# A selective-scan kernel: TensorE's and ScalarE's queues reordered, the carried columns made by a maximum on VectorE

### What is the reference?

```python
def _stage(x, i, ...):                       # i = 0, 1; E, N, R, K = 256, 16, 8, 4
    xn = leaky_relu(batch_norm(x), 0.01)
    u = xn.transpose(0, 2, 3, 1).reshape(B, L, C)     # 4 x 4096 x 128
    un = layer_norm(u) * ln_gamma[i] + ln_beta[i]
    xm, z = split(un @ W_in[i])
    xm = silu(causal_depthwise_conv(xm, conv_w[i], K) + conv_b[i])
    dbl = xm @ W_xp[i]
    dt = softplus(dbl[..., :R] @ W_dt[i] + b_dt[i])
    Bm, Cm = dbl[..., R:R + N], dbl[..., R + N:]
    dA = exp(dt[..., None] * -exp(A_log[i]))
    dBx = dt[..., None] * Bm[:, :, None, :] * xm[..., None]
    h = dA_t * h + dBx_t ; y = einsum('ben,bn->be', h, C_t)      # scan over L
    y = (y + Dp[i] * xm) * silu(z)
    return u + y @ W_out[i]
x = _stage(_stage(x, 0), 1) + x
t = t + attention(layer_norm(t))             # t: x as tokens
t = t + top2_of_8_experts(layer_norm(t))
```

### Which lines change?

Three things. The tables move: TensorE turns the rows of B and C at step 1, and both halves of the turn back are at step 10, gated together at 11; within a step the gathers now come ahead of convolution, gate and step size, and the turn back and projection behind them. The two `prep` banks are swapped for most side jobs, with their waits. On ScalarE the decay that goes to PSUM is queued right behind the decays that go to SBUF, ahead of the side jobs of the step; the square moves from step 12 to 13; two of the scaling operations move into the visit to the other function tables; the small history copy goes from VectorE to ScalarE. On VectorE the carried columns are made by `tensor_reduce` with `max` over an axis of one element instead of `tensor_copy`.

```diff
@@ -31,13 +31,14 @@
 BC_GROUP, BC_SLOTS, BC_COPIES = 2, 4, 16
 DECAYS_AHEAD, PRODUCT_AHEAD = 4, 2
 
-PE_AT = dict(dbl=0, conv=((0, 0, 0), (1, 0, 1), (1, 0, 2), (2, 0, 3), (2, 1, 0), (3, 1, 1), (3, 1, 2), (4, 1, 3)),
-             gate=5, step=6, turn_x=8, turn_rows=9, back=(10, 10), out=12, centre=12, var=14, first_sums=3)
-ACT_AT = dict(rows=0, sums=2, visit=5, turned=9, leaky=10, square=12, spread=13, rstd=14,
+PE_AT = dict(dbl=0, turn_rows=1, conv=((1, 0, 0), (1, 0, 1), (2, 0, 2), (2, 0, 3), (3, 1, 0), (3, 1, 1), (4, 1, 2), (4, 1, 3)),
+             gate=5, step=6, turn_x=9, back=10, out=12, centre=12, var=14, first_sums=3)
+ACT_AT = dict(rows=0, turned_rows=1, sums=2, visit=5, leaky=9, turned_x=9, history=12, square=13, spread=13, rstd=14,
               scaled=((0, 6, 0), (0, 6, 1), (1, 6, 2), (1, 6, 3), (1, 7, 0), (2, 7, 1), (3, 7, 2), (3, 7, 3), (3, 8, 0),
-                      (4, 8, 1), (4, 8, 2), (4, 8, 3), (10, 14, 0), (10, 14, 1), (11, 14, 2), (11, 14, 3), (11, 15, 0),
-                      (12, 15, 1), (12, 15, 2), (13, 15, 3), (15, 3, 0), (15, 3, 1), (15, 3, 2), (15, 3, 3)))
-DVE_AT = dict(step_x=8, gated=(11, 12), residual=13, statistics=14, normed=15)
+                      (4, 8, 1), (10, 14, 0), (10, 14, 1), (11, 14, 2), (11, 14, 3), (11, 15, 0),
+                      (12, 15, 1), (12, 15, 2), (13, 15, 3), (15, 3, 0), (15, 3, 1), (15, 3, 2), (15, 3, 3)),
+              visit_scaled=((8, 2), (8, 3)))
+DVE_AT = dict(step_x=8, gated=11, residual=13, statistics=14, normed=15)
 ...
 
         def conv_bank(t, h):
-            return ring[h] if t in FIRST else y_bank[h] if t in SECOND else prep[h]
+            return ring[h] if t in FIRST else y_bank[h] if t in SECOND else prep[1 - h]
 
         def z_bank(t, h):
-            return (ring[2], dtx_bank)[h] if t in FIRST else prep[h]
 ...
                         pe.wait_ge(S["y_done"], OPEN + (t - 3) * HALVES)
-                        pe.wait_ge(S["brow_ready"], OPEN + t - 1)
+                        pe.wait_ge(S["dtx_copied"], OPEN + (t - 1) * 2)
 ...
-                def turn_rows(t):
+                def turn_rows(t, end):
 
                     if t in FIRST:
                         pe.wait_ge(S["zs_ready0"], OPEN + t + 1)
                     else:
-                        pe.wait_ge(S["dtx_copied"], OPEN + t * 2 + 1)
+                        pe.wait_ge(S["normed_ready"], OPEN + min(t + 2, end))
+                        pe.wait_ge(S["y_done"], OPEN + max(t - 2, 0) * HALVES)
                     pe.wait_ge(S["rows_ready"], OPEN + t + 1)
 ...
                     pe.wait_ge(S["sums_copied"], OPEN + t * HALVES + h + 1)
-                    if h == 0:
-                        if has2:
-                            pe.wait_ge(S["dtx_copied"], OPEN + (t + 3) * 2)
-                        else:
-                            pe.wait_ge(S["resid_done"], OPEN + t)
-                    elif has2:
-                        pe.wait_ge(S["brow_ready"], OPEN + t + 3)
+                    if has2:
+                        pe.wait_ge(S["dtx_copied"], OPEN + (t + 2) * 2 + h + 1)
+                    elif h == 0:
+                        pe.wait_ge(S["resid_done"], OPEN + t)
                     else:
                         pe.wait_ge(S["y_done"], OPEN + t * HALVES)
 ...
                             turn_back(*nxt, 0)
                         if has1 and m == AT["dbl"]:
                             dbl(t + 1, end)
-                        if has1 and m == AT["step"]:
-                            step(t + 1, 0)
-                            step(t + 1, 1)
                         if has1 and m == AT["turn_rows"]:
-                            turn_rows(t + 1)
-                        if q and m == AT["back"][0]:
-                            back(t - 1, 0, has1)
-                        if q and m == AT["out"]:
-                            project(t - 1)
+                            turn_rows(t + 1, end)
                         for at, h, k in AT["conv"]:
                             if has2 and m == at and h == 0:
                                 conv(t + 2, h, k)
                         if turn:
                             turn_back(*nxt, 1)
-                        for at, h, k in AT["conv"]:
-                            if has2 and m == at and h == 1:
-                                conv(t + 2, h, k)
-                        if has1 and m == AT["gate"]:
-                            gate(t + 1, 0, has2)
-                            gate(t + 1, 1, has2)
-                        if has1 and m == AT["turn_x"]:
-                            turn_x(t + 1, 0)
-                            turn_x(t + 1, 1)
                         if q and m < 2:
                             gather(t - 1, N - 2 + m)
                         if m == AT["first_sums"]:
@@ -584,8 +565,23 @@
                                 gather(t, n)
                         if m >= AT["first_sums"]:
                             gather(t, m - 2)
-                        if q and m == AT["back"][1]:
+                        for at, h, k in AT["conv"]:
+                            if has2 and m == at and h == 1:
+                                conv(t + 2, h, k)
+                        if has1 and m == AT["gate"]:
+                            gate(t + 1, 0, has2)
+                            gate(t + 1, 1, has2)
+                        if has1 and m == AT["step"]:
+                            step(t + 1, 0)
+                            step(t + 1, 1)
+                        if has1 and m == AT["turn_x"]:
+                            turn_x(t + 1, 0)
+                            turn_x(t + 1, 1)
+                        if q and m == AT["back"]:
+                            back(t - 1, 0, has1)
                             back(t - 1, 1, has1)
+                        if q and m == AT["out"]:
+                            project(t - 1)
                         if has3 and m == AT["centre"]:
                             centre(t + 3)
                         if has3 and m == AT["var"]:
 ...
+                def history(t):
+
+                    if t % NJ == 0:
+                        act.wait_ge(S["conv_ready1"], OPEN + max(t - 1, 0))
+                        act.mul(un[:, 0:HIST], ones[:, 0:HIST],
+                                neg_beta[:, stage_of(t):stage_of(t) + 1]).then_inc(S["history_ready"], 1)
+                    elif t % 2 == 0:
+                        act.wait_ge(S["normed_ready"], OPEN + t)
+                        act.wait_ge(S["conv_ready1"], OPEN + t - 1)
+                        act.copy(un[:, 0:HIST], un[:, 2 * CH:2 * CH + HIST]).then_inc(S["history_ready"], 1)
+
 ...
                         nxt = (t, m + 1) if m + 1 < N else (t + 1, 0)
                         if ahead[0] < end:
                             decays(*ahead)
+                        if nxt[1] not in TURNED and nxt[0] < end:
+                            half_decay(*nxt)
                         if has1 and m == AT["rows"]:
                             rows(t + 1)
+                        if has1 and m == AT["turned_rows"]:
+                            turned_rows(t + 1)
                         if q and m == AT["sums"]:
                             copy_sums(t - 1)
+                        for at, n, b in AT["scaled"]:
+                            of = t if at < n else t + 1
+                            if m == at and of < end:
+                                scale(of, n, b)
                         if has1 and m == AT["visit"]:
                             act.preload_act_table_set(SILU_TABLES)
                             if has2:
                                 for h in range(HALVES):
                                     silu_x(t + 2, h)
+                            for n, b in AT["visit_scaled"]:
+                                scale(t, n, b)
                             for h in range(HALVES):
                                 silu_z(t + 1, h)
                             soft_visit(t + 1)
-                        if has1 and m == AT["turned"]:
+                        elif m == AT["visit"]:
+                            for n, b in AT["visit_scaled"]:
+                                scale(t, n, b)
+                        if has3 and m == AT["leaky"]:
+                            leaky(t + 3)
+                        if has1 and m == AT["turned_x"]:
                             for i in range(2):
                                 turned_x(t + 1, i)
-                            turned_rows(t + 1)
-                        if has3 and m == AT["leaky"]:
-                            leaky(t + 3)
+                        if has3 and m == AT["history"]:
+                            history(t + 3)
+                        if has1 and m == AT["spread"]:
+                            spread(t + 1)
                         if has3 and m == AT["square"]:
                             square(t + 3)
-                        if has1 and m == AT["spread"]:
-                            spread(t + 1)
```

(38 more changed lines are left out.)

### Where does the old version spend its time?

How to read it: one execution, slowest core, us unless ns; L and a number is a source line. 1 busy time by engine, 2 the same in 40 slices (tenths; PEclk the granted TensorE clock), 3 DMA queues, 4 the chain that set the end, 5 groups by cost and what they waited for, 6 DMA issues and landing times. The chain is left out here.

```text
span 3120.7 us, 35463 instructions; the slowest of 8 cores (3112.2 to 3120.7 us)
## 1 busy us (share of the span) xinstructions
PE 2336.6 (75%) x10537; PEld 1450.0 (46%) x10537; DVE 2451.2 (79%) x2651; ACT 1975.5 (63%) x3462; POOL 2017.7 (65%) x1074
## 2 busy tenths in 40 slices
PE   4677677776777777777777777767677776799999
PEld 2445455454544454454444544553445445433332
DVE  3888889888898888898888988992988899543334
ACT  2766667676776667766677766753767676455541
POOL 0777778777787877787777877881878688500000
PEclk9888888888988889888998889877888888899999
DMA  4655555555555555555555555641755455000000
GB/s 129 165 124 122 120 123 137 132 119 123 123 139 127 125 117 136 132 125 129 118 135 134 122 119 124 146 112 33 174 131 124 116 135 120 19 1 0 0 1 14
DMA packets 80126, 337.52 MB, mean 108 GB/s; under 512 B 10664, under 2 KB 12864, under 8 KB 58944
## 3 DMA queue, kind: packets, MB, share of 16 engines
q1 hardware_dynamic: 79936, 335.26, 45.8%
HBM read 292.24 MB, written 42.99 MB: 107 GB/s over the span
## 5 line engine op out<-in xcount | busy, mean ns | idle before, releaser
L1061 POOL TENSOR_TENSOR hc<-work,bc_ring 128x1024 f32<-128x1024 f32 x640 | 1509.7, 2359 | 532.4 <-DVE work L920 476.1
L920 DVE TENSOR_TENSOR_SCAN work<-work,kept,bank 128x512 f32<-128x512 f32 x770 | 967.3, 1262 | 66.3 <-PE bank L501 44.3
L516 PE MATMUL bank<-ident,hc 128*128 128x128 f32 x5120 | 739.3, 295 | 32.2 <-POOL hc L1061 31.9
L516 PEld LDWEIGHTS bank<-ident,hc 128*128 128x128 f32 x5120 | 663.3, 155 | 211.7 <-issue 169.0
L739 ACT ACTIVATE work<-dt_s,A_s 128x512 f32<-128x512 f32 x880 | 592.8, 709 | 8.9 <-DVE kept L927 8.4
L920 DVE TENSOR_TENSOR_SCAN work<-bank,kept,bp 128x512 f32<-128x512 f32 x350 | 444.0, 1269 | 183.0 <-ACT bank L749 183.0
L1051 POOL TENSOR_TENSOR bp<-dtx,bc_ring 128x512 f32<-128x512 f32 x400 | 509.6, 1274 | 98.3 <-DMA bc_ring<-bc_rows_dram 97.3
L501 PE MATMUL bank<-ident,scaled 128*128 128x128 f32 x1920 | 306.0, 293 | 302.6 <-DVE work L920 220.8
L501 PEld LDWEIGHTS bank<-ident,scaled 128*128 128x128 f32 x1920 | 230.0, 149 | 418.9 <-issue 234.5
L724 ACT ACTIVATE scaled<-dtx_T,B_T 128x256 f32<-128x256 f32 x960 | 422.0, 495 | 0.0
L749 ACT ACTIVATE bank<-dt_s,A_s 128x512 f32<-128x512 f32 x400 | 272.8, 682 | 129.7 <-DVE work L920 128.0
(11 more groups left out here) (195 smaller groups left out, 2524.7 us busy)
## 6 DMA issues: line engine op xcount, KB each, us to landing
bc_ring<-bc_rows_dram SPq DMA_DIRECT2D x160, 1024.0 KB, 7.6
bc_ring<-bc_rows_dram SPq DMA_DIRECT2D x80, 768.0 KB, 6.5
bc_rows_dram<-xp_rows SPq DMA_DIRECT2D x40, 1024.0 KB, 7.8
bc_ring<-bc_rows_dram SPq DMA_DIRECT2D x80, 512.0 KB, 5.0
XS<-in_x_dram SPq DMA_DIRECT2D x32, 256.0 KB, 7.3
work<-in_x_dram SPq DMA_DIRECT2D x2, 2048.0 KB, 18.9
XO<-in_x_dram SPq DMA_DIRECT2D x1, 2048.0 KB, 9.2
bc_ring<-in_x_dram SPq DMA_DIRECT2D x1, 2048.0 KB, 27.5
```

What stands on the lines that cost most here:

```text
L516: last = mm(y_bank[h][:, b * P:(b + 1) * P], hc[:, g % HRING, h, b * P:(b + 1) * P], ident[:, :], is_transpose=True, start=n == 0 and b == ...
L920: dve.tensor_tensor_scan(slot, decay, update, kept[:, k:k + 1] if t % NJ else zero_c, ALU.mult, ALU.add).then_inc(S["scan_done"], 1)
L1061: TT(hc[:, g % HRING, :, :], work[:, g % WRING, :, :], spread_row(t, c_row(n)).rearrange("p (o c) -> p o c", o=1).to_broadcast([P, HALVES, ...
```

### What were the times without the change?

| | us |
|---|---|
| median of 3 runs (lowest, highest) | 3164.67 (3118.96, 3214.94) |
| profiled execution, its time | 3122.5 |
| its span | 3120.7 |
| VectorE busy | 2451.2 (79%) |
| TensorE busy | 2336.6 (75%) |
| GpSimd busy | 2017.7 (65%) |
| ScalarE busy | 1975.5 (63%) |

### What was predicted before the run?

VectorE was taken to set the pace: 7.4 us (copies) and 3 us (ring) per chunk, cut to 7.3 for GpSimd; forty chunks take about 290 us off 3122.5, giving 2830 us, range 2730 to 2950.

### What happened to the run time?

Change in run time: -14.6%.

The change took the kernel from about 3120 to 2679 us: the ratio of the times is 0.854, 95% interval 0.843 to 0.864. The profiled execution took 2679.6 us (2677.8 us span).

A forecast was written before the change was run, and what follows sets the result against it.

The forecast's parts named there:

- ring of waits: TensorE waits for gated halves, ScalarE's square for centring, VectorE's scan for the PSUM decay; 3 of nearly 5 us per chunk saved.
- VectorE sets the pace: In the scan stages VectorE works 56 us of a 64 us chunk, GpSimd 49.6, mostly idling for VectorE's scans.
- The copy waits for GpSimd, the maximum doesn't: VectorE's carried columns: eight copies per chunk probably wait for GpSimd operations, 893 ns median; the maximum should cost near 144 ns.
- its 7.4 us: VectorE's time per chunk saved by making the carried columns with the maximum; 297 us over 320 copies.
- The PSUM decay ahead of the square: ScalarE's queue: with both halves gated at step 11 and square at 13, counted on for 3 us per chunk.
- The discount for GpSimd: GpSimd's 49.6 us of work per chunk stays and its waits can't vanish: a chunk of 56 to 57 us likelier than 54.
- The way to the other side: TensorE's new queue order makes new waits of 8 us per chunk that eat the gain: 3150 us; slower given 0.02.

### Why was the prediction wrong?

**The outcome and its cause.** The kernel went from 3120 to 2679 us, ratio 0.854 (0.843 to 0.864); 2830 us was forecast, 2730 at the lowest. Two causes nearly add up. The new order of the queues, with the old copy, gives 3120 to 2844 us (ratio 0.912, 0.910 to 0.914); the maximum in place of the copy, with the old order, gives 2938 us. The two savings are 276 and 182 us, 458 together, and 441 were measured. The order is the larger, and most of it is one ring of waits: in the kernel before TensorE stood over 5 us per chunk before the projection, for the second gated half, with gathers, turned inputs and the centring matmul behind it, ScalarE's square behind that matmul, the decay in PSUM behind the square and VectorE's scan behind the decay. Once through the ring, in the timelines of TensorE, ScalarE (L642 is the square, L749 the decay in PSUM) and VectorE in the kernel before:

```profile
1541.98 3.78 PE L544 MATMUL bank<-y_T,w_out 128*128 128x512 f32 x4 [5.52 <-DVE y_T L934]
...
1548.34 0.60 ACT L642 ACTIVATE ln<-bank 128x512 f32<-128x512 f32 x1 [9.15 <-PE bank L401]
1548.84 0.69 ACT L749 ACTIVATE bank<-dt_s,A_s 128x512 f32<-128x512 f32 x1
...
1549.56 1.28 DVE L920 TENSOR_TENSOR_SCAN work<-bank,kept,bp 128x512 f32<-128x512 f32 x1 [6.44 <-ACT bank L749]
```

Gating both halves at step 11, putting the projection behind the gathers and the square one step later, with nothing else changed, gave 2884 us, 238 of the order's 276 us; the square alone gave 3032 us.

**VectorE sets the pace: right.** It was busy 56 us of a 64 us chunk. With the order alone it was busy 98.5% of the time. In the changed kernel it works 48.5 us of 52.4.

**The copy waits for GpSimd, the maximum doesn't: right in mechanism and in busy time.** The forecast took 7.4 us per chunk off VectorE's work, and its work fell from 55.9 to 48.5. The timeline of the kernel before shows what the copy waits for:

```profile
1501.10 2.36 POOL L1061 TENSOR_TENSOR hc<-work,bc_ring 128x1024 f32<-128x1024 f32 x1 [0.60 <-DVE work L920]
...
1502.02 1.47 DVE L927 COPY kept<-work 128x4 f32<-128x4 f32 x1
...
1551.01 2.36 POOL L1061 TENSOR_TENSOR hc<-work,bc_ring 128x1024 f32<-128x1024 f32 x1 [7.15 <-DVE work L920]
...
1552.53 0.87 DVE L927 COPY kept<-work 128x4 f32<-128x4 f32 x1
```

These two copies end at 1503.49 and 1553.40 us, each 0.03 us after a GpSimd operation (1503.46, 1553.37); from 620 to 1620 us 116 of the 124 copies end 0.01 to 0.04 us after one. The maximum reads and writes the same four elements behind the same scans and takes 120 to 159 ns. The Trainium skill, SBUF — State Buffer, section Who interferes with whom, says that a copy can enter a mode that needs the port pair shared with GpSimd and then waits for the whole instruction that holds it, and that `tensor_reduce` on trn2 never contends; the trace agrees with both, 2081 ns at the worst for the copy and 159 for the maximum.

**But its 7.4 us were taken to reach the end whole, and they did not.** The maximum took the chunk from 64.0 to 59.6 us in the old order and from 55.7 to 52.4 us in the new one: 4.4 and 3.3 us. By the whole times, over forty chunks, it was 4.6 (182 us) and 4.1 us (2844 to 2679). Most of the rest became waits. In the old order VectorE then waits up to 6.2 us in a chunk at ScalarE's visit to the other function tables, where the turned input is queued behind TensorE's gate matmuls, and its idle time goes from 8.1 to 10.6 us; in the new one its idle time goes from 0.8 back to 3.9 us. With the copy in place, part of its time lay where VectorE would have waited otherwise.

**The ring of waits: right in kind, mis-sized at less than half.** The forecast counted on 3 of the nearly 5 us per chunk that VectorE waited for the PSUM decay. That wait was larger already: the 1000 us from which it was read hold the change of stage and 12 such waits (75.5 us); the stretch from 620 to 1620 us has 16 of them, 100.2 us, 6.4 us per chunk. The order was worth 8.3 us per chunk with the copy (64.0 to 55.7) and 7.2 with the maximum (59.6 to 52.4). By the whole times, over forty chunks, these are 6.9 and 6.5 us: the stretch leaves out the start and the change of stage. The order also removes the smaller waits around the ring, VectorE's idle time going from 8.1 to 0.8 us, and with those three places moved TensorE's projection gets faster. In the kernel before, behind its wait of 5.52 us, it ran at a granted clock of 0.50, which is the 1.2 GHz level:

```profile
1541.98:1545.55 3.57, 3.57 (x4) 1.39 (x5) 1.14 (x1) 0.00 (x0) 1.88 (x1) 0.50 0.87 203
```

The projection's group from 620 to 1620 us, in the kernel before, with gate, projection and square moved, and in the changed kernel:

```profile
L544 PE MATMUL bank<-y_T,w_out 128*128 128x512 f32 x64 | 59.3, 1081 | 82.7 <-DVE y_T L934 82.7
```

```profile
L544 PE MATMUL bank<-y_T,w_out 128*128 128x512 f32 x68 | 33.3, 612 | 6.4 <-DVE y_T L934 6.4
```

```profile
L541 PE MATMUL bank<-y_T,w_out 128*128 128x512 f32 x76 | 56.3, 883 | 0.0
```

One projection matmul went from 1081 to 612 ns with the three places moved, 1.9 us per chunk for four, which the table of waits doesn't show as a wait. In the changed kernel it took 883 ns, so only 0.8 us per chunk of this is left there: the gathers just ahead of the projection shown here come behind a 2.07 us wait of TensorE for GpSimd and ran at 0.50 (the projection's own stretch at 0.68):

```profile
1545.95:1547.71 1.76, 1.76 (x8) 1.76 (x9) 1.76 (x3) 0.87 (x2) 1.76 (x2) 0.50 1.01 233
```

How much of TensorE's faster work reached the chunk is not shown.

**The PSUM decay ahead of the square was named as one of the three things that break the ring: wrong.** With this decay put back behind ScalarE's other work of the step, in the changed kernel, the time was 2648 us in one run, 30 us less. Moving the square to step 13 suffices there, since the next steps, 14 and 15, need no such decay: with the square alone moved in the kernel before, VectorE's wait for this decay was gone.

**The discount for GpSimd: the step that put the time outside the range.** The forecast had 10.4 us per chunk by VectorE's account (11.6 were measured in the stretch, 11.0 by the whole times), and then took only 7.3 of them, because GpSimd's 49.6 us of work was untouched and its waits were not thought to shrink so far: a chunk of 56 to 57 us. They shrank from 14.4 to 2.8 us and the chunk came to 52.4. GpSimd was no limit even there: with over 5 us per chunk of its work left out (half of the columns of its input products not made), the time was 2676 instead of 2679 us, and its waits for VectorE grew from 53 to 153 us in a stretch of 1000. Without the discount the same sum gives 3122.5 less 40 times 10.4, 2707 us. That it comes so near to 2679 is luck in part: the copy's term was too large (7.4 against 4.1 to 4.6 us per chunk by the whole times) and the ring's too small (3 against 6.5 to 6.9).

**The way to the other side**, a loss of the gain to new waits of 8 us per chunk by TensorE's new order, did not come: the order alone left VectorE 0.8 us of idle time.

What stays open: the 40 us between the three moved places (2884 us) and the whole order (2844 us), to which of its other parts they belong (the rows of B and C turned earlier, the turned input a step later, the gathers ahead of the convolution's second half, the swapped banks, the history columns on ScalarE); how the 238 us divide between gate and projection, which were not moved one by one; and why the decay in its early place costs 30 us.

### What carries over to other kernels?

A second engine that mostly waits for the bottleneck is a floor only at its busy time, not above it: don't discount a gain because it would have to run at 95%; here it did. A wait at the head of an in-order queue can cost more than its own row shows, as everything queued behind it inherits it, and here TensorE's matmuls behind a 5.5 us wait ran at a granted clock of 0.50; follow each long wait of any engine to the one it ends in, even if that engine is not the bottleneck. A tiny copy on VectorE whose median is many times its minimum is waiting for something: compare its end with the ends of GpSimd's operations, and try an operation of another kind that gives the same values.

### What was not expected of the hardware?

The granted clock of TensorE was higher where it was busier: 0.89 at 366 busy us of 500 before, 0.92 at 391 with gate, projection and square moved, 0.93 at 419 after. In the two places looked at above, the level of 0.50 stands behind a wait of TensorE, of 5.52 and of 2.07 us.

Six of VectorE's eight additions with both inputs in SBUF (`tile + XS` in the second stage) now wait for GpSimd; none did before. Before and after, by line (min/median/max ns):

```profile
L948 DVE TENSOR_TENSOR XO<-XO,XS x8: 658/664/693, 2305.2 to 2695.6; 128x512 f32<-128x512 f32 x8
```

```profile
L954 DVE TENSOR_TENSOR XO<-XO,XS x8: 661/1372/1395, 1924.5 to 2250.4; 128x512 f32<-128x512 f32 x8
```

One of them in the timeline of the kernel before, then one in that of the changed kernel:

```profile
2305.16 0.66 DVE L948 TENSOR_TENSOR XO<-XO,XS 128x512 f32<-128x512 f32 x1
...
2305.40 2.64 POOL L1061 TENSOR_TENSOR hc<-work,bc_ring 128x1024 f32<-128x1024 f32 x1
```

```profile
1924.04 1.26 POOL L1057 TENSOR_TENSOR bp<-dtx,bc_ring 128x512 f32<-128x512 f32 x1
1924.49 1.36 DVE L954 TENSOR_TENSOR XO<-XO,XS 128x512 f32<-128x512 f32 x1
1925.26 2.81 POOL L1067 TENSOR_TENSOR hc<-work,bc_ring 128x1024 f32<-128x1024 f32 x1
```

In the changed kernel the six additions start some 0.4 us into a GpSimd product; this one ends at 1925.85 us, 0.55 us after that product (1925.30), and the GpSimd operation that starts within it takes 2.81 us instead of 2.36. In the kernel before the additions started in the last 0.1 us of a GpSimd operation or with none under way, and none was held up, but GpSimd was: six times the operation that started within an addition took 2.63 or 2.64 us. The Trainium skill, SBUF — State Buffer, section Who interferes with whom, says that a VectorE instruction with two SBUF inputs contends with a GpSimd instruction that reads SBUF; the rows agree.
